# Decay factors of the dense path: rows copied by small DMAs instead of two half-tile matrix products

## The chip, the core and the metric

The kernel runs on one core of one Trainium2 chip. The metric is the device time of one execution in microseconds (us). TensorE (PE) does the matrix products, VectorE (DVE), ScalarE (ACT) and GpSimd (POOL) the elementwise work, SyncE (SP) issues nearly all DMAs.

## The reference, cut to what matters

The input x (8 x 1024 x 512) goes through two residual blocks. The first adds a layer norm, a projection and a depooled context. The second is gated linear attention with a dense path (gates gk1) and a path routed to one of 4 experts (gates gk2), 8 heads of 64:

```python
gk1 = (log_sigmoid(x @ Wg1a @ Wg1b + bg1) / 16).reshape(B, L, H, DK)
gk2 = (log_sigmoid(x @ Wg2a @ Wg2b + bg2) / 16).reshape(B, L, H, DK)
def chunk_gla(q, k, v, gk, C=64):      # chunks of 64 tokens
    g = cumsum(gk, within the chunk); g_last = g[:, -1]
    qg = q * exp(g); kg = k * exp(-g)
    o_intra = tril(qg @ kg.T) @ v
    chunk_kv = (k * exp(g_last - g)).T @ v
    decay = exp(g_last)
    S = S * decay + chunk_kv           # state, chunk after chunk
    o = o_intra + qg @ S_before
```

What the change concerns is `decay`: for each chunk, head and key channel the exponential of the sum of the gates over the 64 tokens.

## The kernel before, in words

The 8192 tokens are cut into 64 tiles of 128 tokens. A tile is treated as two halves of 64 tokens, that is two chunks, but with one cumulative sum that is counted from the middle of the tile: the matrix `cum_mat` has -1/16 for the second half's tokens at or before a row, and +1/16 for the first half's tokens after it. `e1p` and `e1m` are exp(+G) and exp(-G) of that sum G for the dense path. The recurrent `state` has 5 slots per pair of heads: slot 0 is the dense path, slots 1 to 4 the experts. It is scaled twice per tile, by the decay of the previous tile's second half times that of this tile's first half (`dec_first`, one multiplication by POOL, L485).

Each engine runs its own program, written out by hand: `step(i, u)`, 66 times, the middle ones in a hardware loop of two steps. Step i works on three tiles at once: a = i (depooling, input projection, x1), b = i-1 (gates, q, k, v, exponentials, transposes) and c = i-2 (attention, state, output projection). Nothing schedules the work but this order and the semaphores: `at(engine, s["name"], tile)` makes an engine wait until the named event has happened for that tile.

The decay factors are made in step b thus. After the 12 products of the input projection (`w_made`) and the wait for `silu_made`, PE makes four products into bank 2 (L893 to L900): two 0/1 weight matrices of 128 x 10 (`half_r` for the dense gates, `z2_half` for the routed ones; 10 = two halves x 5 slots) against the rounded gates `gate_hi` and their rests `gate_lo`, all accumulated into one 10 x 512 block. `half_r` has its entries in slot 0 only, `z2_half` in slots 1 to 4. Then ACT takes the exponential of the 10 rows into `dec_rows` (L646), PE transposes them in four pieces (L924), ACT copies the 128 x 40 result into `dec` (L658), DVE forms `dec_first` (L1296) and POOL scales `state` (L485). `dec_rows` lies in the first rows of `k1`, which is free once POOL has made `kt1` (L462).

What stands around it, in PE's order: the four products (L898, L899), 16 small products `kvd` (L905), the transpose of `e2p` (waits for DVE's `kv1_added`, L1262), of `kt2`, of `e1p`, of `kt1` (waits for DVE's `state_added`, L1273, among others), the transpose of the decay rows (L924), of `o_n` and of `x1` (both wait for `x1_made`, L1280), then the attention and output products and, at the head of the next step, the `low` products.

SP's order in a step is: load of the context, load of x, then the broadcast of one row of `depool` to all partitions (`depool_last`, L338), then the store of the output. POOL writes `resid` (L478), which is the same memory as `e1m`, and DVE needs it for x1 (L1280).

Of the kernel before, what the change touches and what calls it, by code (L numbers as in the profile page):

```python
# [26 lines left out]
P = 128  # L27
# [19 lines left out]
def xattn_ffn(nc, x, ctx_in, lens, w_in, b_in, g_res, g_init, wq, wk, wv, wqa, wqb, wka, wkb,  # L47
# [14 lines left out]
    with stack:  # L62
# [3 lines left out]
        def sem(name):  # L66
# [86 lines left out]
        half_r = sb("half_r", [P, 2, SLOTS], F32R)  # L153
        z2_half = sb("z2_half", [P, 2, SLOTS], F32R)
# [19 lines left out]
        dec = sb("dec", [P, 2, 2, PAIRS, SLOTS])  # L174
        dec_first = sb("dec_first", [P, 2, PAIRS, SLOTS])
        kt1 = sb("kt1", [P, 2, D])
        kt2 = sb("kt2", [P, D])
        dec_rows = k1[0:2 * SLOTS, :]
# [62 lines left out]
            gt1_made gt2_made dec_made dec_rowed dec_turned gt1_exped gt2_exped dec_exped dec_kept  # L241
# [25 lines left out]
        def summed(eng, tile, parts=2 * NE + 1):  # L267

            eng.wait_ge(s["o_sum"], (2 * NE + 1) * tile + parts)

# [25 lines left out]
        def _(sp):  # L296
# [35 lines left out]
            def step(i, u):  # L332
                if not isinstance(i, int) or i + 1 < NT:
                    load_ctx(i + 1, 1 - u)
                    load_x(i + 1, 1 - u)
                if live(i):
                    at(sp, s["dep_copied"], i)
                    sp.dma_start(depool_last[:, :], depool[P - 1:P, :].unsqueeze(1).to_broadcast([1, P, D])).then_inc(s["dep_moved"], 16)  # L338
# [16 lines left out]
        def _(pool):  # L355
# [72 lines left out]
            def step(i, u):  # L428
# [44 lines left out]
                if live(a):  # L473
                    at(pool, s["dep_copied"], a)
                    at(pool, s["kt1_made"], a - 1)
                    at(pool, s["x1_made"], a - 1)
# [16 lines left out]
        def _(act):  # L493
# [53 lines left out]
            def step(i, u):  # L547
# [59 lines left out]
                if live(b):  # L607
# [20 lines left out]
                    sc.activation(sig[:, :], sig[:, :], ACT.Exp, scale=-1.0).then_inc(s["sig_made"], 1)  # L628
                if live(c):
# [13 lines left out]
                if live(b):  # L643
                    at(act, s["dec_made"], b)
                    at(act, s["kt1_made"], b)
                    sc.activation(dec_rows, bank[2][0:2 * SLOTS, :], ACT.Exp).then_inc(s["dec_rowed"], 1)  # L646
# [11 lines left out]
                    sc.copy(dec[:, pb, :, :, :], bank[2][:, 0:2 * PAIRS * SLOTS].rearrange("p (a j s) -> p j a s", a=PAIRS, j=2))\  # L658
                        .then_inc(s["dec_exped"], 1)
# [17 lines left out]
        def _(pe):  # L677
# [60 lines left out]
            def step(i, u):  # L738
# [155 lines left out]
                if live(b):  # L894
                    at(pe, s["silu_made"], b)
                    for z, sums in ((0, half_r), (1, z2_half)):
                        sums = sums[:, :, :].rearrange("p j s -> p (j s)")
                        mm(bank[2][0:2 * SLOTS, :], sums, gate_hi[:, z, :], start=(z == 0), stop=False)  # L898
                        last = mm(bank[2][0:2 * SLOTS, :], sums, gate_lo[:, z, :], start=False, stop=(z == 1))  # L899
                    last.then_inc(s["dec_made"], 1)  # L900
# [7 lines left out]
                if live(b):  # L908
# [12 lines left out]
                    at(pe, s["dec_rowed"], b)  # L921
                    turn(4, kt1[:, pb]).then_inc(s["k1_turned"], 1)
                    for k in range(KC):
                        last = te.transpose(bank[2][:, 2 * SLOTS * k:2 * SLOTS * (k + 1)], dec_rows[:, k * P:(k + 1) * P],  # L924
                                            ident[0:2 * SLOTS, 0:2 * SLOTS])
# [30 lines left out]
        def _(dve):  # L956
# [59 lines left out]
            for sums in (half_r, z2_half):  # L1016
                then(ve.tensor_scalar(sums[:, :, :], keep[:, 0:2 * SLOTS].rearrange("p (j s) -> p j s", j=2), 0.0, None, ALU.mult))
            then(ve.tensor_copy(half_r[:, :, 0:1], half_z[:, :].unsqueeze(2)))
# [48 lines left out]
            def step(i, u):  # L1067
# [76 lines left out]
                if live(b):  # L1144
                    at(dve, s["z_made"], b)
                    at(dve, s["silu_made"], b - 1)
# [11 lines left out]
                    ve.scalar_tensor_tensor(z2_half[:, :, 1:SLOTS], l_rank[:, :].unsqueeze(1).to_broadcast([P, 2, NE]), l_best[:, 0:1],  # L1158
# [133 lines left out]
                if live(b):  # L1292
                    at(dve, s["dec_exped"], b)
                    at(dve, s["state_first"], b - 2)
                    if live(c):
# [47 lines left out]
```

## Time and profile before

| | us |
|---|---|
| median of 3 runs | 2296.98 (2294.97 to 2298.64) |
| the profiled execution | 2295.77 |
| its span, first to last instruction | 2294.0 |
| PE busy | 2222.4 (97%) |
| DVE busy | 1976.1 (86%) |
| ACT busy | 1326.7 (58%) |
| POOL busy | 1088.6 (47%) |
| granted TensorE clock, mean | 0.987 of full speed |

Times are microseconds unless marked ns. A row of the timeline has the start, the duration, the engine, the line of the kernel, the operation with output and inputs, and in brackets how long the engine had been idle and what released it. Busy times of PE overlap, because products are pipelined: what one product costs in a row of equal ones is the distance from start to start, not its duration. The chain of waits goes back from the last instruction to what released each step.

### The profile page before, as it was taken

What the parts mean: (1) busy time and instruction counts of PE and PEld (TensorE: products, weight loads), DVE (VectorE), ACT (ScalarE), POOL (GpSimd) and SP (SyncE); (2) the same over time, 40 slices, a digit from 0 to 9 for tenths busy, and PEclk for the clock granted to TensorE, in tenths of its full rate; (3) what the DMA queues carried; (4) which work ended last, traced back from release to release, by engine and by line L of the source; (5) the groups of instructions that cost most, each with busy time, mean ns of one, the idle gap of its engine ahead of it and who ended that gap; (6) DMA issues with size and microseconds to landing.
All of it is one profiled execution on the core that took longest, in us unless ns stands there. A gap on an engine that the chain in (4) does not pass through costs nothing.

```text
span 2294.0 us, 48692 instructions
## 1 busy us (share of the span) xinstructions
PE 2222.4 (97%) x15983; PEld 1669.3 (73%) x15983; DVE 1976.1 (86%) x4315; ACT 1326.7 (58%) x2527; POOL 1088.6 (47%) x888
## 2 busy tenths in 40 slices
PE   5499999999999999999999999999999999999997
PEld 3377777777777777777777777777777777777775
DVE  5788988988888888888888898898898898888886
ACT  1465655655655655655665565565565566565563
POOL 4544544444444444544544544454454444444452
PEclk8699999999999999999999999999999999999999
DMA  4233233233233223323323323323323323323320
GB/s 125 42 43 38 34 45 43 27 44 46 25 43 46 26 43 46 27 42 46 27 41 46 28 40 46 32 37 45 40 29 45 46 25 44 46 25 43 46 13 16
DMA packets 45041, 91.10 MB, mean 40 GB/s; under 512 B 9108, under 2 KB 9204, under 8 KB 45016
## 3 DMA queue, kind: packets, MB, share of 16 engines
q1 hardware_dynamic: 39968, 89.20, 31.0%
q10 hardware_dynamic: 5048, 1.59, 0.3%
q8 instruction: 13, 0.21, 0.0%
q14 instruction: 12, 0.10, 0.0%
HBM read 57.22 MB, written 16.78 MB: 32 GB/s over the span
## 4 chain that ended last, share of the span: by engine, by line
PE 95%; DVE 3%; issue 1%; ACTq 0%; ACT 0%; POOL 0%; DMA 0%; DVEq 0%; POOLq 0%
PE pair_r L734 11%; PE pair_r L736 10%; PE pair_r L735 10%; PE pair_a L749 6%; PE pair_a L886 5%; PE pair_o L728 4%; PE pair_o L945 3%; PE pair_r L772 3%; PE pair_r L728 3%; PE pair_o L757 3%; PE pair_o L764 3%; PE pair_o L949 3%; PE pair_o L946 3%; PE pair_a L780 2%; PE pair_o L787 2%; PE pair_o L879 2%
## 5 line engine op out<-in xcount | busy, mean ns | idle before, releaser
L454 POOL TENSOR_TENSOR gate_lo<-gate_l,gate_hi 128x512 fp32r<-128x512 f32 x128 | 163.8, 1301 | 302.2 <-ACT gate_hi L601 302.2
L440 POOL TENSOR_TENSOR rs_a<-var_a,minus_half 128x2 f32<-128x2 f32 x64 | 45.2, 706 | 414.8 <-DVE var_a L1115 414.8
L559 ACT CAST xhat_hi<-pair_o 128x512 fp32r<-128x512 f32 x64 | 37.6, 587 | 234.0 <-PE pair_o L728 234.0
L641 ACT ACTIVATE v_e<-pair_r,onehot_rs 128x512 f32<-128x512 f32 x256 | 155.2, 690 | 15.2 <-PE pair_a L886 15.2
L485 POOL TENSOR_TENSOR state<-state,dec_first 128x1280 f32<-128x1280 f32 x64 | 149.6, 2337 | 9.2 <-DVE dec_first L1296 3.4
L462 POOL TENSOR_TENSOR kt<-k,e1m 128x512 f32<-128x512 f32 x64 | 83.7, 1308 | 136.0 <-ACT e1m L621 136.0
L472 POOL TENSOR_TENSOR o_rs<-o_var,minus_half 128x8 f32<-128x8 f32 x64 | 128.8, 2012 | 6.8
L583 ACT ACTIVATE gate_l<-gate_l 128x1024 f32<-128x1024 f32 x64 | 67.9, 1061 | 109.5 <-DVE gate_l L1148 109.5
L886 PE MATMUL pair_a<-v_e,kt 128*64 128x256 f32 x1024 | 126.4, 389 | 3.5 <-DVE o L1216 3.5
L470 POOL TENSOR_TENSOR o<-o,g_silu 128x512 f32<-128x512 f32 x64 | 81.9, 1280 | 99.3 <-ACT q L633 99.3
L886 PEld LDWEIGHTS pair_a<-v_e,kt 128*64 128x64 f32 x1024 | 68.5, 138 | 79.6 <-issue 48.5
L480 POOL TENSOR_TENSOR rs<-var,minus_half 128x1 f32<-128x1 f32 x64 | 35.9, 560 | 184.3 <-DVE var L1291 184.3
L580 ACT ACTIVATE q<-pair_r,rs 128x512 f32<-128x512 f32 x64 | 44.1, 689 | 119.2 <-PE pair_r L736 119.2
L633 ACT ACTIVATE q<-o 128x512 f32<-128x512 f32 x64 | 40.3, 630 | 122.0 <-DVE e1p L1226 116.7
L734 PE MATMUL pair_r<-w_in_hi,xhat_hi 128*128 128x512 f32 x256 | 108.7, 425 | 0.0
L734 PE MATMUL pair_r<-wv_hi,xn_hi 128*128 128x512 f32 x256 | 108.5, 424 | 0.0
L945 PE MATMUL pair_o<-wo_hi,xhat_hi 128*128 128x512 f32 x256 | 107.3, 419 | 0.7 <-ACT xhat_hi L663 0.7
L734 PE MATMUL pair_r<-wk_hi,xn_hi 128*128 128x512 f32 x256 | 106.4, 416 | 0.0
L734 PE MATMUL pair_r<-wq_hi,xn_hi 128*128 128x512 f32 x256 | 106.4, 416 | 0.0
L1317 DVE TENSOR_TENSOR x_late<-pair_o,x_late 128x512 f32<-128x512 f32 x64 | 44.3, 692 | 70.0 <-PE pair_o L949 70.0
L735 PE MATMUL pair_r<-wv_lo,xn_hi 128*128 128x512 f32 x256 | 101.4, 396 | 0.0
L736 PE MATMUL pair_r<-wv_hi,xn_lo 128*128 128x512 f32 x256 | 101.4, 396 | 0.0
(384 smaller groups left out, 7794.0 us busy)
## 6 DMA issues: line engine op xcount, KB each, us to landing
ctx<-in_ctx SPq DMA_DIRECT2D x64, 512.0 KB, 3.6
xs<-in_x SPq DMA_DIRECT2D x64, 256.0 KB, 3.7
depool_last<-depool SPq DMA_DIRECT2D x64, 256.0 KB, 11.1
out<-x_late SPq DMA_DIRECT2D x64, 256.0 KB, 2.0
ctx<-in_L_xattn_W_in SPq DMA_DIRECT2D x1, 1024.0 KB, 6.7
q<-in_L_ffn_Wq SPq DMA_DIRECT2D x2, 256.0 KB, 7.2
state<-in_L_ffn_Wo SPq DMA_DIRECT2D x4, 128.0 KB, 7.9
b_in_s<-in_L_xattn_b_in ACTq DMA_DIRECT2D x1, 256.0 KB
```

The costliest lines, as they stand in the source:

```text
L454: g.tensor_tensor(gate_lo[:, z, :], gate_l[:, z, :], gate_hi[:, z, :].bitcast(F32), ALU.subtract).then_inc(s[lo], 1)
L462: g.tensor_tensor(kt1[:, pb, :], k1[:, :], e1m[:, :], ALU.mult).then_inc(s["kt1_made"], 1)
L472: g.tensor_tensor(o_rs[:, :], o_var[:, :], minus_half[:, :], ALU.pow).then_inc(s["o_rs_made"], 1)
L485: g.tensor_tensor(state[:, :, :, :], state[:, :, :, :], dec_first[:, pb, :, :].unsqueeze(3).to_broadcast([P, PAIRS, SLOTS, DK]), ALU.mult) ...
L641: last = sc.mul(v_e[:, e, :], bank[3][:, :], onehot_rs[:, e:e + 1])
L728: last = te.transpose(bank[bk][:, k * P:(k + 1) * P], src[:, k * P:(k + 1) * P], ident[:, :])
L734: mm(dst, x_hi[:, k, :], w_hi[:, k, :], start=(k == 0), stop=False)
L735: mm(dst, x_hi[:, k, :], w_lo[:, k, :], start=False, stop=False)
L736: return mm(dst, x_lo[:, k, :], w_hi[:, k, :], start=False, stop=(k == KC - 1))
L749: last = mm(pair_a[:, j, pr * P:(pr + 1) * P], kt[rows(j), pr, :], qt[rows(j), pr, :], start=first and pr == 0, stop=not first, skip_group ...
L886: last = mm(bank[bk][rows(j), which * NE * DK:(which + 1) * NE * DK], kt2[:, hd], v_e[:, :, hd], start=True, stop=True)
L945: mm(bank[2][:, :], o_t_hi[:, k, :], wo_hi[:, k, :], start=(k == 0), stop=False)
```

## The change

For the dense path the gate sums are no longer made by products. The sum over a half is already in G: at the last token (row 127) G is minus or plus the sum over the second half, so row 127 of `e1m` is the decay factor of the second half up to an inversion; row 0 of `e1m` has the sum over the first half without its first token, and the missing factor is made from the gate of token 0. So:

- PE makes two products instead of four, for the routed gates alone, into 8 rows (`z2_half` loses its slot 0, `half_r` is gone, and so are three small DVE instructions of the prologue).
- ACT gets one more exponential per tile, of row 0 of `gate_l`, 1 x 512, after the last exponential of `sig` (semaphore `lead_made`).
- SP gets three DMAs per tile of one row of 512 numbers each into rows 8, 9 and 10 of `dec_rows`: rows 0 and 127 of `e1m`, row 0 of `gate_l` (semaphore `dense_in`). It waits for `kt1_made` and `lead_made` first.
- PE transposes 11 rows instead of 10. ACT copies the result in three pieces (128 x 32, 128 x 8 and 128 x 4, the last into `dec_lead`). DVE inverts the second half's four columns and multiplies the first half's four by `dec_lead`, ahead of `dec_first` (semaphore `dec_ratio`).
- `dense_in` is waited for by PE ahead of the transpose of `kt1`, by POOL ahead of `resid`, which overwrites `e1m`, and by DVE ahead of the next write of `gate_l`.

PE's program inside the loop, from the last product of the input projection to the transpose of `x1`. Before:

```order
L736 MATMUL pair_r<-w_in_hi,xhat_lo 128x512
L898 MATMUL pair_o<-gate_hi,half_r 10x512 [waits silu_made]
L899 MATMUL pair_o<-gate_lo,half_r 10x512
L898 MATMUL pair_o<-gate_hi,z_half 10x512
L899 MATMUL pair_o<-gate_lo,z_half 10x512
L905 MATMUL pair_o<-v,kt 64x64 [waits dep_copied]
L905 MATMUL pair_o<-v,kt 64x64 x7
L728 MATMUL pair_a<-ident,e2p 128x128 [waits kv1_added,qt2_made]
...
L728 MATMUL pair_o<-ident,kt 128x128 [waits dep_copied,dec_rowed,state_added,kt1_made]
L728 MATMUL pair_o<-ident,kt 128x128 x3
L924 MATMUL pair_o<-ident,k 128x10 x4
```

With the change (between the rows shown, the transposes of `kt2` and `e1p` are left out in both):

```order
L754 MATMUL pair_r<-w_in_hi,xhat_lo 128x512
L915 MATMUL pair_o<-gate_hi,z_half 8x512 [waits silu_made]
L916 MATMUL pair_o<-gate_lo,z_half 8x512
L921 MATMUL pair_o<-v,kt 64x64 [waits dep_copied]
L921 MATMUL pair_o<-v,kt 64x64 x7
L746 MATMUL pair_a<-ident,e2p 128x128 [waits kv1_added,qt2_made]
...
L746 MATMUL pair_o<-ident,kt 128x128 [waits dec_rowed,dep_copied,dense_in,state_added,kt1_made]
L746 MATMUL pair_o<-ident,kt 128x128 x3
L941 MATMUL pair_o<-ident,k 128x11 x4
```

Two products of 512 columns are gone ahead of `kvd`, and one wait (`dense_in`) has joined those ahead of the transpose of `kt1`.

SP's program for one step inside the loop. Before:

```order
L322 DMA ctx<-in_ctx 128x1024
L316 DMA xs<-in_x 128x512 [waits resid_made]
L338 DMA depool_last<-depool 128x1x512 [waits dep_copied]
L341 DMA out<-x_late 128x512 [waits res_made]
```

With the change (`k` is the memory of `dec_rows`):

```order
L329 DMA ctx<-in_ctx 128x1024
L323 DMA xs<-in_x 128x512 [waits resid_made]
L346 DMA k<-e1m 1x16x32 [waits lead_made,kt1_made]
L347 DMA k<-e1m 1x16x32
L348 DMA k<-gate_l 1x16x32
L351 DMA depool_last<-depool 128x1x512 [waits dep_copied]
L354 DMA out<-x_late 128x512 [waits res_made]
```

The three row copies stand between the loads and the broadcast of the `depool` row; each row goes in 16 pieces of 32 numbers.

The diff, cut to its core:

```diff
-        half_r = sb("half_r", [P, 2, SLOTS], F32R)
-        z2_half = sb("z2_half", [P, 2, SLOTS], F32R)
+        z2_half = sb("z2_half", [P, 2, NE], F32R)
...
+        dec_lead = sb("dec_lead", [P, PAIRS])
-        dec_rows = k1[0:2 * SLOTS, :]
+        ROUTED = 2 * NE
+        ROWS = ROUTED + 3
+        dec_rows = k1[0:ROWS, :]
...
+        def dense_rows(eng, tile):
+
+            if not isinstance(tile, int) or 0 <= tile < NT:
+                eng.wait_ge(s["dense_in"], 48 * tile + 48)
... (SP)
+                if live(i - 1):
+                    at(sp, s["kt1_made"], i - 1)
+                    at(sp, s["lead_made"], i - 1)
+                    sp.dma_start(dec_rows[ROUTED:ROUTED + 1, :], e1m[0:1, :]).then_inc(s["dense_in"], 16)
+                    sp.dma_start(dec_rows[ROUTED + 1:ROUTED + 2, :], e1m[P - 1:P, :]).then_inc(s["dense_in"], 16)
+                    sp.dma_start(dec_rows[ROUTED + 2:ROUTED + 3, :], gate_l[0:1, 0, :]).then_inc(s["dense_in"], 16)
... (POOL, ahead of resid)
+                    dense_rows(pool, a - 1)
... (ACT)
+                    at(act, s["l_lo1_made"], b)
+                    sc.activation(gate_l[0:1, 0, :], gate_l[0:1, 0, :], ACT.Exp, scale=1.0 / NORMALIZER).then_inc(s["lead_made"], 1)
...
-                    sc.activation(dec_rows, bank[2][0:2 * SLOTS, :], ACT.Exp).then_inc(s["dec_rowed"], 1)
+                    sc.activation(dec_rows[0:ROUTED, :], bank[2][0:ROUTED, :], ACT.Exp).then_inc(s["dec_rowed"], 1)
...
-                    sc.copy(dec[:, pb, :, :, :], bank[2][:, 0:2 * PAIRS * SLOTS].rearrange("p (a j s) -> p j a s", a=PAIRS, j=2))\
-                        .then_inc(s["dec_exped"], 1)
+                    turned = bank[2][:, 0:PAIRS * ROWS].rearrange("p (a r) -> p a r", a=PAIRS)
+                    sc.copy(dec[:, pb, :, :, 1:SLOTS], turned[:, :, 0:ROUTED].rearrange("p a (j e) -> p j a e", j=2))
+                    sc.copy(dec[:, pb, :, :, 0], turned[:, :, ROUTED:ROUTED + 2].rearrange("p a j -> p j a"))
+                    sc.copy(dec_lead[:, :], turned[:, :, ROUTED + 2]).then_inc(s["dec_exped"], 1)
... (PE)
-                    for z, sums in ((0, half_r), (1, z2_half)):
-                        sums = sums[:, :, :].rearrange("p j s -> p (j s)")
-                        mm(bank[2][0:2 * SLOTS, :], sums, gate_hi[:, z, :], start=(z == 0), stop=False)
-                        last = mm(bank[2][0:2 * SLOTS, :], sums, gate_lo[:, z, :], start=False, stop=(z == 1))
-                    last.then_inc(s["dec_made"], 1)
+                    sums = z2_half[:, :, :].rearrange("p j e -> p (j e)")
+                    mm(bank[2][0:ROUTED, :], sums, gate_hi[:, 1, :], start=True, stop=False)
+                    mm(bank[2][0:ROUTED, :], sums, gate_lo[:, 1, :], start=False, stop=True).then_inc(s["dec_made"], 1)
...
+                    dense_rows(pe, b)
                     turn(4, kt1[:, pb]).then_inc(s["k1_turned"], 1)
... (DVE: prologue, ahead of gate_l, ahead of dec_first)
-            for sums in (half_r, z2_half):
-                then(ve.tensor_scalar(sums[:, :, :], keep[:, 0:2 * SLOTS].rearrange("p (j s) -> p j s", j=2), 0.0, None, ALU.mult))
-            then(ve.tensor_copy(half_r[:, :, 0:1], half_z[:, :].unsqueeze(2)))
...
+                    dense_rows(dve, b - 1)
...
+                    ve.reciprocal(dec[:, pb, 1, :, 0], dec[:, pb, 1, :, 0]).then_inc(s["dec_ratio"], 1)
+                    ve.tensor_tensor(dec[:, pb, 0, :, 0], dec[:, pb, 0, :, 0], dec_lead[:, :], ALU.mult).then_inc(s["dec_ratio"], 1)
+                    dve.wait_ge(s["dec_ratio"], 2 * b + 2)
```

## Rows read from the trace of the kernel before

**Rows 1.** The page: busy time of the engines, and the chain of waits by engine.

```profile
PE 2222.4 (97%) x15983; PEld 1669.3 (73%) x15983; DVE 1976.1 (86%) x4315; ACT 1326.7 (58%) x2527; POOL 1088.6 (47%) x888
...
PE 95%; DVE 3%; issue 1%; ACTq 0%; ACT 0%; POOL 0%; DMA 0%; DVEq 0%; POOLq 0%
```

**Rows 2.** Stretches of one step each: busy time, granted clock (PEclk), DMA share.

```profile
1146.38:1180.43 34.05, 33.98 (x249) 25.57 (x247) 30.04 (x66) 20.44 (x39) 16.32 (x13) 1.00 0.31 38
1180.43:1214.63 34.20, 34.20 (x250) 25.87 (x249) 29.93 (x66) 20.44 (x39) 16.32 (x13) 1.00 0.32 39
```

**Rows 3.** Timeline of PE, first of these steps: start, duration, line, operation.

```profile
1171.58 0.39 PE L898 MATMUL pair_o<-gate_hi,half_r 128*10 128x512 f32 x1
...
1172.04 0.39 PE L898 MATMUL pair_o<-gate_hi,z_half 128*10 128x512 f32 x1
...
1173.20 0.66 PE L728 MATMUL pair_a<-ident,e2p 128*128 128x128 f32 x4
...
1174.57 0.60 PE L728 MATMUL pair_o<-ident,kt 128*128 128x128 f32 x4
```

**Rows 4.** Timeline of DVE: the first step, then two rows of the second.

```profile
1171.89 0.67 DVE L1262 TENSOR_TENSOR state<-state,pair_a 128x512 f32<-128x512 f32 x1
...
1173.32 0.42 DVE L1273 TENSOR_TENSOR state<-state,pair_o 128x256 f32<-128x256 f32 x1
...
1205.80 0.68 DVE L1262 TENSOR_TENSOR state<-state,pair_a 128x512 f32<-128x512 f32 x1
...
1207.71 0.74 DVE L1280 SCALAR_TENSOR_TENSOR x<-pair_r,rs_a,e1m 128x512 f32<-128x512 f32 x1
```

**Rows 5.** Timeline of PE, the same transpose in the second step and in the last full one.

```profile
1207.26 0.66 PE L728 MATMUL pair_a<-ident,e2p 128*128 128x128 f32 x4
...
2263.55 0.63 PE L728 MATMUL pair_a<-ident,e2p 128*128 128x128 f32 x4 [2.36 <-DVE state L1262]
```

**Rows 6.** Timeline of DVE, the instruction that released it.

```profile
2262.74 0.67 DVE L1262 TENSOR_TENSOR state<-state,pair_a 128x512 f32<-128x512 f32 x1
```

**Rows 7.** Groups by line, ACT and DVE: busy, mean ns, idle before and releaser.

```profile
L646 ACT ACTIVATE k<-pair_o 10x512 f32<-10x512 f32 x64 | 37.6, 587 | 91.6 <-PE pair_o L899 91.6
...
L658 ACT COPY dec<-pair_o 128x40 f32<-128x40 f32 x64 | 12.3, 193 | 5.6
...
L1296 DVE SCALAR_TENSOR_TENSOR dec_first<-dec,keep 128x20 f32<-128x20 f32 x63 | 15.1, 239 | 22.4 <-ACT dec L658 22.4
```

**Rows 8.** Timeline of ACT: ahead of the output products, and behind the exponentials.

```profile
1176.13 0.59 ACT L663 CAST xhat_hi<-pair_r 128x512 fp32r<-128x512 f32 x1 [0.39 <-PE pair_r L728]
...
1198.91 0.65 ACT L628 ACTIVATE x<-x 128x512 f32<-128x512 f32 x1
1201.35 0.63 ACT L633 ACTIVATE q<-o 128x512 f32<-128x512 f32 x1 [1.79 <-DVE e1p L1226]
```

**Rows 9.** Timeline of POOL and SP, second step.

```profile
1198.15 1.30 POOL L462 TENSOR_TENSOR kt<-k,e1m 128x512 f32<-128x512 f32 x1 [2.12 <-ACT e1m L621]
...
1205.44 1.30 POOL L478 TENSOR_TENSOR e1m<-depool,xs 128x512 f32<-128x512 f32 x1
...
1205.31 0.49 SPq L338 DMA_DIRECT2D depool_last<-depool  x1
```

**Rows 10.** The page: DMA issues, size of each, median us from issue to landing.

```profile
xs<-in_x SPq DMA_DIRECT2D x64, 256.0 KB, 3.7
depool_last<-depool SPq DMA_DIRECT2D x64, 256.0 KB, 11.1
out<-x_late SPq DMA_DIRECT2D x64, 256.0 KB, 2.0
```

**Rows 11.** Timeline of DVE in the prologue, around the instructions that go.

```profile
52.24 0.17 DVE L1017 TENSOR_SCALAR half_r<-keep 128x10 fp32r<-128x10 f32 x1
...
52.86 0.68 DVE L1023 TENSOR_TENSOR ctx<-ctx,pair_z 128x512 f32<-128x512 f32 x1
```

More of the change, by code:

```diff
@@ L240, in xattn_ffn @@
             same_made same_used
-            gt1_made gt2_made dec_made dec_rowed dec_turned gt1_exped gt2_exped dec_exped dec_kept
+            gt1_made gt2_made dec_made dec_rowed lead_made dense_in dec_ratio dec_turned gt1_exped gt2_exped dec_exped dec_kept
             qt1_made qt2_made k2d_made kt1_made kt2_made
@@ L921, in step @@
                     at(pe, s["dec_rowed"], b)
+                    dense_rows(pe, b)
                     turn(4, kt1[:, pb]).then_inc(s["k1_turned"], 1)
                     for k in range(KC):
-                        last = te.transpose(bank[2][:, 2 * SLOTS * k:2 * SLOTS * (k + 1)], dec_rows[:, k * P:(k + 1) * P],
-                                            ident[0:2 * SLOTS, 0:2 * SLOTS])
+                        last = te.transpose(bank[2][:, ROWS * k:ROWS * (k + 1)], dec_rows[:, k * P:(k + 1) * P],
+                                            ident[0:ROWS, 0:ROWS])
                     last.then_inc(s["dec_turned"], 1)
@@ L1157, in step @@
                     at(dve, s["dec_made"], b - 1)
-                    ve.scalar_tensor_tensor(z2_half[:, :, 1:SLOTS], l_rank[:, :].unsqueeze(1).to_broadcast([P, 2, NE]), l_best[:, 0:1],
+                    ve.scalar_tensor_tensor(z2_half[:, :, :], l_rank[:, :].unsqueeze(1).to_broadcast([P, 2, NE]), l_best[:, 0:1],
                                             half_z[:, :].unsqueeze(2).to_broadcast([P, 2, NE]), ALU.is_equal, ALU.mult)
```

## The prediction, made before the changed kernel had run

> **What bounds the kernel now.** I read the page first. PE is busy for 97% of the span and the chain of waits lies on PE for 95% [rows 1], so an instruction taken from PE counts unless another engine is as late. Then I cut the span into steps. Two steps in a row, from the first `low` product to the next, last 34.05 and 34.20 us; PE is busy for 33.98 and 34.20 us of that at full clock, DVE for 30.04 and 29.93, ACT for 20.44 and POOL for 16.32 [rows 2]. The reader is to see two things: PE has no hole, and DVE has only 4 us of holes. Since DVE starts its step when PE has made the `low` products, and PE later waits for DVE, the question is how far DVE is ahead of PE at the places behind the change. That is read by laying the two timelines side by side (next part).
>
> **What is removed.** Two of the four products of 512 columns. The first of the dense pair starts at 1171.58, the first of the routed pair at 1172.04 [rows 3]: 0.46 us for two. PE is full there, so everything behind it on PE can start 0.46 us earlier. The two that stay go from 10 to 8 output rows; they still pass 512 columns each, and I change nothing for that. There are 64 tiles. In the last one PE stood 2.36 us behind the products waiting for DVE's `kv1_added` [rows 5], so it gains nothing: 63 x 0.46 = 29.0 us.
>
> In the prologue three small DVE instructions go; they stand one behind the other from 52.24, each waiting for the one before, and the next large one starts at 52.86 [rows 11]: 0.62 us. I count 0.6 us.
>
> **What could catch up with PE.** Each wait behind the products has a lead of DVE over PE, end of the DVE instruction to start of the PE one:
> - `kv1_added`: 1171.89 + 0.67 = 1172.56 against 1173.20 [rows 3, 4], 0.64 us; in the other parity 1205.80 + 0.68 = 1206.48 against 1207.26 [rows 4, 5], 0.78 us. The shortest lead that this pair of instructions can have is shown by the last tile, where PE did wait: 2262.74 + 0.67 = 2263.41 to 2263.55 [rows 5, 6], 0.14 us. So with 0.46 taken off, 0.18 and 0.32 us are left, 0.04 and 0.18 more than needed. It fits, barely.
> - `state_added`: 1173.74 against 1174.57 [rows 3, 4], 0.83 - 0.46 = 0.37 us left.
> So I expect PE to keep its whole 0.46 us in nearly all tiles, and take 1 us off the sum for the half of the tiles that has 0.04 us to spare (32 tiles by 0.03). ACT's copies behind the transposes start at PE's transposes and move forward with them; `x1_made` is needed two transposes later still.
>
> **What is added, engine by engine.**
> - ACT, exponential of one row of 512: the nearest row is the exponential of 10 x 512, 587 ns [rows 7]; 128 x 512 takes 0.65 [rows 8], so the number of rows matters little. It stands between 1199.56, where L628 ends, and 1201.35, where L633 starts after 1.79 us of idling for DVE's `e1p` [rows 8]. Hidden; without that cover 0.59 us on ACT.
> - ACT, three copies instead of one of 193 ns [rows 7]: between nothing (the first is smaller than before) and 2 x 0.19 = 0.39 us more; I take 0.39. Behind it ACT stood idle for 0.39 us, waiting for PE's transpose [rows 8]. Hidden, just. Each 0.1 us beyond that would push `xhat_hi`, for which the output products wait, and cost up to 6 us in all, if these had no lead.
> - DVE, an inversion and a product of 128 x 4, and a wait for both: the nearest row is `dec_first` itself, 239 ns for 128 x 20 [rows 7]. Two such are 0.48 us, nothing at all the other bound; I take 0.4. DVE stood idle for 22.4 us in 63 times ahead of `dec_first`, waiting for ACT [rows 7], and in the steps it has 4 us of holes in all [rows 2], which lie around this place: I take the pair as hidden; without a hole it would be 0.4 x 63 = 25 us. POOL's scaling of the state starts some 0.4 us later and has nothing behind it.
> - DVE, one wait ahead of `gate_l`, for rows that landed in the step before: the nearest row for a wait is the 0.14 us from DVE to PE [rows 5, 6], zero is the other end. I take 0, since the instruction ahead of it is a long one.
> - PE, four transposes of 11 instead of 10 rows: nothing. POOL and PE get one wait each for the DMAs: behind POOL's stand `resid` and the norm factor of x1, for which DVE waits; behind PE's, the rest of its step.
> - SP: `kt1` is made at 1198.15 + 1.30 = 1199.45 [rows 9], and the new ACT row at about 1199.56 + 0.59 = 1200.15. SP then issues three DMAs at about 0.5 us each, as L338 takes 0.49 [rows 9], the last at 1201.2. A landing takes 2.0 us for `out`, 3.7 for `xs`, 11.1 for `depool_last` [rows 10]. The three carry 2 KB each against 256 KB, so I take the low end, 2.0 us, and both other values as bounds: 1203.2, or 1204.9, or 1212.3. POOL needs them at 1205.44 [rows 9], PE at 1174.57 + 34.05 - 0.46 = 1208.16 [rows 2, 3]. By the first two nothing waits. Behind them on SP stands `depool_last`, due at 1205.31 [rows 9], when SP has long been free.
>
> Of such copies the Trainium skill has a rule that speaks against the change: its page "DMA: Bandwidth & Descriptors", section "Specifications", names 512 bytes as the least for full rate, since below it a write becomes a read and a write. The rows here go in pieces of 128 bytes. No row of the trace of before shows a copy of that kind; if the rule doubled the landing to an estimated 4 us, POOL would still find the rows in time, and only rival C, below, would get a better chance by it.
>
> **The sum.** From the profiled execution's 2295.77: - 29.0 - 0.6 + 1.0 = 2267.2 us. The median of the runs shown is 1.2 us above the profiled one, so I forecast 2296.98 - 28.6 = 2268.4 us.
>
> **Rivals.**
> - B, DVE becomes the bound. For it speaks that its lead at `kv1_added` shrinks to 0.04 us more than needed in one parity [rows 3 to 6], and that DVE starts each step behind PE's `low` products, so that it can't run ahead on its own. If the added waits, or a slower run of DVE beside a POOL instruction that has moved, make its part up to there 0.1 to 0.4 us longer, PE loses 0.0 to 0.36 in one parity and 0.0 to 0.22 in the other; with 0.3 us it is 0.26 and 0.12, mean 0.19, times 63 = 12 us less: 2280 us. Against it: nothing heavy is added in that part.
> - C, slower, the DMAs land late. The place is POOL's `resid`, which overwrites `e1m` and so must wait for the row copies; DVE needs it for x1. DVE takes it at 1207.71 [rows 4] and POOL needs 1.30 us [rows 9], so it can start as late as 1206.4: a landing up to 1206.4 - 1201.2 = 5.2 us costs nothing. Each us more is a us per tile, and from 5.2 + 0.46 = 5.7 us on, the kernel is slower than before. With the 11.1 us of `depool_last`, the one DMA here that reads a single partition [rows 10], it would be 5.9 x 63 = 372 us more, less the 28.6: about 2640 us. For it speaks that these copies read a single partition as well; against it that `depool_last` moves 128 rows of 2 KB out of it and these one row each.
> - D, nothing changes: the products lay beside something as long, as the 16 small `kvd` products waiting for `dep_copied`. Then 2297 us. Against it stand the leads above; all were longer than 0.46 us.
>
> **How the numbers follow.** My forecast holds with 0.75, and by itself spans 2265 (no loss, 1 us more from the prologue) to 2272 (0.05 us lost per tile). B has 0.13 (2272 to 2284), C 0.07, D 0.05. The range of 2264 to 2282 takes in the forecast and nearly all of B; it leaves out C and D. A measurement of this kernel can tell 0.2%, 4.6 us, from no change: faster is A and B, 0.88; same is D, 0.05; slower is C, 0.07.
>
> **What would show it.** In the profile of the changed kernel: two steps last 33.6 and 33.75 us; PE is still at 97% and DVE's share rises to 87 or 88% with the same work plus 0.3 us per tile; PE's wait for `kv1_added` stays below 0.1 us; the row copies land within 4 us of their issue and before POOL's `resid`; ACT's idle time ahead of the square of `o` falls by about 0.6 us per tile and nothing on PE moves for it. The forecast is wrong if steps last over 33.8 us, if POOL waits for a DMA ahead of `resid`, or if PE's idle time ahead of a transpose grows.

## The result and the profile after

The changed kernel takes 2271.16 us (median of 4 runs, 2265.91 to 2271.72) against 2297.28 us for the kernel before beside it: a ratio of 0.988 with a 95% interval of 0.9868 to 0.9893, 26.1 us less. The forecast was 2268.4 us, in a range of 2264 to 2282. The profiled execution took 2271.72 us, its span is 2270.0 us, 24.0 us under the 2294.0 of before.

The page of the changed kernel, busy time of the engines and the chain of waits by engine, which answers to [rows 1]:

```profile
PE 2197.9 (97%) x15855; PEld 1662.0 (73%) x15855; DVE 1988.9 (88%) x4440; ACT 1364.6 (60%) x2719; POOL 1089.4 (48%) x888
...
PE 95%; DVE 3%; issue 0%; ACTq 0%; POOL 0%; ACT 0%; DMA 0%; POOLq 0%; DVEq 0%
```

PE has 128 matmuls less (2 x 64) and 24.5 us less busy time, and still holds the chain. DVE and ACT have more to do. The stretches of two steps (columns as in [rows 2]: busy time and count of PE, PEld, DVE, ACT, POOL, granted clock, DMA share, GB/s):

```profile
1165.57:1199.15 33.58, 33.58 (x246) 25.54 (x245) 30.14 (x68) 21.03 (x42) 16.34 (x13) 1.00 0.33 39
1199.15:1232.89 33.74, 33.66 (x246) 25.55 (x245) 30.22 (x68) 21.03 (x42) 16.34 (x13) 1.00 0.33 39
```

Each step is 0.45 or 0.47 us shorter (means of the two parities, 34.05 to 33.60 and 34.20 to 33.73), as two products are. From the first `low` product to that of the last tile, 63 steps, the time fell from 2144.60 to 2115.77 us, 28.8 us; the prediction had 29.0. At the first `low` product 0.24 us had been gained. What is missing to 24.0 lies behind the loop, from the last `low` product to the end:

```profile
2209.14:2270.00 60.86, 47.92 (x338) 35.57 (x336) 35.09 (x70) 20.25 (x39) 14.19 (x10) 0.86 0.06 15
```

The same stretch of the kernel before:

```profile
2238.20:2294.00 55.80, 43.85 (x340) 32.11 (x338) 34.77 (x68) 19.60 (x36) 14.21 (x10) 0.93 0.05 16
```

It is 5.1 us longer with two matmuls fewer, and the mean granted clock is 0.86 there instead of 0.93: TensorE went to 1.2 GHz twice, for 6.8 us from 2235.7 and for 10.2 us from 2256.2, against once for 6.8 us before. Both times PE had just waited for DVE, in steps 64 and 65:

```profile
2234.49 0.63 PE L746 MATMUL pair_a<-ident,e2p 128*128 128x128 f32 x4 [2.82 <-DVE state L1277]
...
2255.10 2.68 PE L904 MATMUL pair_a<-v_e,kt 128*64 128x256 f32 x16 [3.51 <-DVE o L1231]
```

Where DVE stands against PE, in the first of the two steps and (last two rows) in the second (timeline: start, duration, engine, line):

```profile
1190.75 0.39 PE L915 MATMUL pair_o<-gate_hi,z_half 128*8 128x512 f32 x1
...
1190.95 0.68 DVE L1277 TENSOR_TENSOR state<-state,pair_a 128x512 f32<-128x512 f32 x1
...
1190.98 0.40 PE L916 MATMUL pair_o<-gate_lo,z_half 128*8 128x512 f32 x1
...
1191.92 0.66 PE L746 MATMUL pair_a<-ident,e2p 128*128 128x128 f32 x4
...
1224.82 0.68 DVE L1277 TENSOR_TENSOR state<-state,pair_a 128x512 f32<-128x512 f32 x1
...
1225.66 0.66 PE L746 MATMUL pair_a<-ident,e2p 128*128 128x128 f32 x4
```

`kv1_added` is up at 1191.63, 0.29 us ahead of the transpose that needs it; in the second step at 1225.50, 0.16 us ahead. Before, these leads were 0.64 and 0.78 us [rows 3 to 5], the longer step first, and 0.14 us is the least they can be [rows 5, 6]. DVE has nearly caught up with PE. The order of the two steps takes a correction: the first stretch of [rows 2] begins and the second ends 0.15 us behind a first `low` product, which stand at

```profile
1146.23 0.28 PE L734 MATMUL pair_z<-low_hi,xn_hi 128*128 128x260 f32 x1
...
1180.43 0.28 PE L734 MATMUL pair_z<-low_hi,xn_hi 128*128 128x260 f32 x1
...
1214.48 0.28 PE L734 MATMUL pair_z<-low_hi,xn_hi 128*128 128x260 f32 x1
```

so there the step of 34.20 us comes first and that of 34.05 second. The lead of 0.64 belongs to the step of 34.20 us, as 0.16 does to that of 33.74.

What was added, ACT and DVE grouped by line (busy, mean ns, idle before and what ended it), to be read beside [rows 7]:

```profile
L649 ACT ACTIVATE q<-o 128x512 f32<-128x512 f32 x64 | 40.4, 631 | 91.8 <-DVE e1p L1241 86.5 <-DVE o L1231 5.4
...
L644 ACT ACTIVATE gate_l<-gate_l 1x512 f32<-1x512 f32 x64 | 39.3, 614 | 0.0
...
L675 ACT COPY dec<-pair_o 128x32 f32<-128x32 f32 x64 | 11.9, 185 | 6.6 <-PE pair_o L941 0.8
...
L676 ACT COPY dec<-pair_o 128x8 f32<-128x8 f32 x64 | 11.5, 180 | 0.0
...
L1314 DVE SCALAR_TENSOR_TENSOR dec_first<-dec,keep 128x20 f32<-128x20 f32 x63 | 15.1, 240 | 13.0 <-DVE dec L1310 12.9
...
L1309 DVE RECIPROCAL dec<-dec 128x4 f32<-128x4 f32 x64 | 11.3, 176 | 4.0 <-ACT dec_lead L677 3.7
```

One row of 512 costs ACT 614 ns, as much as 128 rows. DVE's idle time ahead of `dec_first`, 22.4 us before, is now 4.0 us ahead of the new pair and 13.0 behind it, the latter spent waiting for the pair's own result. The row copies: SP's timeline in the first step,

```profile
1185.27 0.53 SPq L346 DMA_DIRECT2D k<-e1m  x1
1185.85 0.58 SPq L347 DMA_DIRECT2D k<-e1m  x1
1186.48 0.58 SPq L348 DMA_DIRECT2D k<-gate_l  x1
```

and the row on their landing among the DMA issues, as in [rows 10]:

```profile
k<-e1m SPq DMA_DIRECT2D x128, 2.0 KB, 1.7
```

The last is issued 20.9 us into this step (21.0 on average) and lands 1.7 us later, at 1188.2; POOL's `resid` starts at 1190.68, 2.5 us after.

### The profile page after: what moved, and what is told of

Its sections match the earlier page's. It is cut to its first block, busy times and chain, and to the rows that moved or that the text cites. A ratio compares the mean times of both kernels' runs of the same rounds, so it can differ in the third digit from the quotient of the medians.

```text
span 2270.0 us, 49193 instructions
## 1 busy us (share of the span) xinstructions
PE 2197.9 (97%) x15855; PEld 1662.0 (73%) x15855; DVE 1988.9 (88%) x4440; ACT 1364.6 (60%) x2719; POOL 1089.4 (48%) x888
## 4 chain that ended last, share of the span: by engine, by line
PE 95%; DVE 3%; issue 0%; ACTq 0%; POOL 0%; ACT 0%; DMA 0%; POOLq 0%; DVEq 0%
PE pair_r L752 11%; PE pair_r L754 10%; PE pair_r L753 10%; PE pair_a L767 6%; PE pair_a L904 5%; PE pair_o L746 4%; PE pair_o L962 3%; PE pair_r L790 3%; PE pair_r L746 3%; PE pair_o L775 3%; PE pair_o L782 3%; PE pair_o L963 3%; PE pair_o L966 3%; PE pair_a L798 3%; PE pair_o L805 2%; PE pair_o L897 2%
## 5 line engine op out<-in xcount | busy, mean ns | idle before, releaser
L963 PE MATMUL pair_o<-wo_lo,xhat_hi 128*128 128x512 f32 x256 | 102.0, 398 | 0.0
```

Of the source, the lines that this page charges most:

```text
L963: mm(bank[2][:, :], o_t_hi[:, k, :], wo_lo[:, k, :], start=False, stop=False)
```

## The experiments

Four questions: does the whole gain come from the two products and do the additions cost nothing; is `kv1_added` what binds next; how late may the row copies be; what happened behind the loop. "Steps" are from `low` product to `low` product, mean of each parity over 55 steps; "63 steps" is the time from the first to the last of them, and "behind them" the time from the last one to the end. These three are from the one profiled execution, which can lie some us off the median of all (only_drop: 2263.63 us, hi_order: 2258.8).

| kernel | median us | ratio to before (95%) | steps us | 63 steps | behind them |
|---|---|---|---|---|---|
| before | 2297.3 to 2298.6 | 1 | 34.05, 34.20 | 2144.6 | 55.8 |
| changed | 2271.16 | 0.988 (0.9868-0.9893) | 33.60, 33.73 | 2115.8 | 60.8 |
| only_drop | 2267.94 | 0.9877 (0.9863-0.9892) | 33.59, 33.74 | 2115.7 | 55.0 |
| only_add | 2295.59 | 0.9994 (0.9985-1.0003) | 34.06, 34.20 | 2145.2 | 55.7 |
| hi_only | 2260.78 | 0.9851 (0.9837-0.9865) | 33.41, 33.70 | 2108.7 | 57.8 |
| cut_w | 2259.19 | 0.9837 (0.9822-0.9851) | 33.41, 33.70 | 2107.8 | 62.2 |
| late_silu | 2269.35 | 0.9877 (0.9858-0.9895) | 33.60, 33.74 | 2117.2 | 57.4 |
| late_qt2 | 2289.02 | 0.9962 (0.995-0.9975) | 33.84, 34.14 | 2137.1 | 57.8 |
| late_kt2 | 2327.65 | 1.0136 (1.0118-1.0155) | 34.50, 34.80 | 2176.8 | 55.5 |
| warm_after | 2265.69 | 0.9858 (0.9843-0.9873) | 33.60, 33.74 | 2116.1 | 55.1 |
| warm_before | 2296.36 | 0.999 (0.9981-0.9999) | 34.05, 34.20 | 2144.5 | 56.8 |
| order_only | 2265.44 | 0.986 (0.9845-0.9875) | 33.60, 33.74 | 2116.2 | 54.7 |
| hi_order | 2255.8 | 0.9817 (0.9803-0.983) | 33.39, 33.66 | 2106.7 | 57.4 |
| hi_order_warm | 2255.35 | 0.9817 (0.9804-0.9831) | 33.38, 33.66 | 2106.3 | 56.3 |

**One half of the change at a time.** The products dropped and nothing added (in the kernel before; the dense path then decays by the routed gates' sum):

```diff
-                    for z, sums in ((0, half_r), (1, z2_half)):
+                    for z, sums in ((1, z2_half),):
...
-                        mm(bank[2][0:2 * SLOTS, :], sums, gate_hi[:, z, :], start=(z == 0), stop=False)
+                        mm(bank[2][0:2 * SLOTS, :], sums, gate_hi[:, z, :], start=True, stop=False)
...
-            then(ve.tensor_copy(half_r[:, :, 0:1], half_z[:, :].unsqueeze(2)))
+            then(ve.tensor_copy(z2_half[:, :, 0:1], half_z[:, :].unsqueeze(2)))
```

> The kernel before with the dense pair of half-tile products left out and nothing put in their place: slot 0 of z2_half carries the routed gates' sum, so the dense path decays by the routed gates and the output differs from the reference. Theory 1 (the gain is two products of 512 columns on a full PE, and all that the change adds lies beside other work): steps last the same 33.60 and 33.73 us as in the changed kernel, total 2268 to 2273 us, no more than 2 us from the changed kernel. Rival (the added row copies, ACT and DVE instructions cost something too): this one is clearly below the changed kernel, by 0.1 us per tile = 6 us or more, under 2265 us.

And everything added, with four products (in the changed kernel, ahead of the two that are left):

```diff
+                    mm(bank[2][0:ROUTED, :], sums, gate_hi[:, 0, :], start=True, stop=False)
+                    mm(bank[2][0:ROUTED, :], sums, gate_lo[:, 0, :], start=False, stop=True)
```

> The changed kernel with two more products of 512 columns put back ahead of the two routed ones (they write the same bank, which the routed ones then start anew), so PE has its four products again and all additions of the change are in. Theory 1: as the kernel before, less some 0.3 us of prologue: steps of 34.05 and 34.20 us, 2295 to 2298 us. Rival (additions cost): over 2300 us.

Two steps of only_drop, then of only_add:

```profile
1163.32:1196.90 33.58, 33.58 (x246) 25.54 (x245) 29.82 (x66) 20.42 (x39) 16.28 (x13) 1.00 0.33 39
1196.90:1230.64 33.74, 33.67 (x246) 25.55 (x245) 29.97 (x66) 20.42 (x39) 16.32 (x13) 1.00 0.32 39
```

```profile
1180.07:1214.13 34.06, 34.06 (x249) 25.72 (x247) 30.25 (x68) 21.03 (x42) 16.34 (x13) 1.00 0.32 39
1214.13:1248.33 34.20, 34.12 (x249) 25.72 (x247) 30.32 (x68) 21.04 (x42) 16.34 (x13) 1.00 0.32 39
```

only_drop has the changed kernel's steps to 0.01 us with 0.3 us less work on DVE and 0.6 less on ACT per step; only_add has those of before with that work in. So in the loop the gain is the two products alone and the additions cost nothing. The totals agree for only_add (0.9994, an interval that holds 1); only_drop is 3.2 us under the changed kernel, more than the 2 that were allowed. With the same steps, that lies outside the loop: in the profiles its first `low` product stands 2.2 us sooner, and the part behind the loop is 5.8 us shorter (55.0 against 60.8).

**What binds next.** Two cuts of PE's work ahead of the transpose of `e2p`: one product less, and four less.

```diff
# hi_only
-                    mm(bank[2][0:ROUTED, :], sums, gate_hi[:, 1, :], start=True, stop=False)
-                    mm(bank[2][0:ROUTED, :], sums, gate_lo[:, 1, :], start=False, stop=True).then_inc(s["dec_made"], 1)
+                    mm(bank[2][0:ROUTED, :], sums, gate_hi[:, 1, :], start=True, stop=True).then_inc(s["dec_made"], 1)
# cut_w
-                        last = times(bank[7][:, :], xhat_hi, xhat_lo, w_in_hi, w_in_lo, k)
+                        mm(bank[7][:, :], xhat_hi[:, k, :], w_in_hi[:, k, :], start=(k == 0), stop=False)
+                        last = mm(bank[7][:, :], xhat_hi[:, k, :], w_in_lo[:, k, :], start=False, stop=(k == KC - 1))
```

> The changed kernel without the gate_lo product of the routed pair (the rest of the gates is left out of the routed decay factors). PE has 0.23 us less ahead of the transpose of e2p, where DVE's kv1_added has a lead of 0.32 us in one parity and 0.18 in the other, and 0.14 is needed. Theory 2 (DVE's kv1_added is next): PE keeps 0.18 of the 0.23 in one parity and 0.04 in the other, mean 0.11, 7 us in all: about 2264 us, steps of 33.42 and 33.70. Rival (PE is still the only bound): 0.23 x 63 = 14.5 us, 2257 us, steps of 33.37 and 33.50.

> The changed kernel without the four products of xhat_lo with w_in_hi in the input projection (the rests of xhat are left out), 0.92 us less on PE ahead of the same place. Theory 2: the floor that DVE sets from the low products to kv1_added holds, steps of 33.42 and 33.71 us, 6 us in all: about 2265 us. Rival (PE only): 58 us, 2213 us. In between it would show how far DVE can come forward by itself.

Two steps of hi_only:

```profile
1161.02:1194.44 33.42, 33.41 (x246) 25.46 (x245) 30.07 (x68) 21.06 (x42) 16.36 (x13) 1.00 0.33 39
1194.44:1228.14 33.70, 33.47 (x246) 25.46 (x245) 30.24 (x68) 21.05 (x42) 16.35 (x13) 1.00 0.33 39
```

Its timeline in the second, the DVE instruction and the transpose of `e2p` that it releases:

```profile
1220.12 0.68 DVE L1276 TENSOR_TENSOR state<-state,pair_a 128x512 f32<-128x512 f32 x1
...
1220.94 0.63 PE L746 MATMUL pair_a<-ident,e2p 128*128 128x128 f32 x4 [0.16 <-DVE state L1276]
```

Two steps of cut_w:

```profile
1157.45:1190.87 33.42, 32.78 (x243) 24.78 (x242) 30.07 (x68) 21.05 (x42) 16.34 (x13) 1.00 0.33 39
1190.87:1224.57 33.70, 32.85 (x243) 24.79 (x242) 30.23 (x68) 21.05 (x42) 16.34 (x13) 1.00 0.33 39
```

And its row among the waits (who waited for whom: us in total, times, longest):

```profile
PE pair_a L746 <- DVE state L1278: 40.1, 63, 2.8
```

Both land on the same steps, 33.41 and 33.70, which were forecast as 33.42 and 33.70 or 33.71 from the leads. In hi_only DVE's instruction ends at 1220.80 and PE starts at 1220.94: the lead is down to the 0.14 us of [rows 5, 6]. In cut_w PE has 0.9 us less to do and stands without work for 0.64 and 0.85 us of the step (33.42 - 32.78, 33.70 - 32.85), waiting 63 times. That is the floor that DVE sets: in the first of these steps it starts on the `low` products' result 1.7 us into the step, and from there to the end of L1278, at 26.1 us, none of its gaps is over 0.18 us. The totals came out lower than forecast by 3 and 6 us, and the steps don't show that. In the profiles the first `low` product of hi_only stands 1.0 us sooner than in the changed kernel and its part behind the loop is 3.0 us shorter; in cut_w these are 3.6 us sooner and 1.3 longer. Of the start little can be read: among kernels with the same prologue as the changed one (93.37 us) the first `low` product stands anywhere between 90.4 and 93.4 us.

**How late the row copies may be.** SP waits for one event more, ahead of the copies (silu, qt2 or kt2, the changed kernel otherwise):

```diff
                     at(sp, s["lead_made"], i - 1)
+                    at(sp, s["silu_made"], i - 1)      # late_qt2: qt2_made, late_kt2: kt2_made
```

> The changed kernel, SP also waits for silu_made (21.4 to 21.7 us into the step) ahead of the three row copies, which are issued 1.8 us later: last issue at about 22.7, landing 1.7 us later at 24.4. POOL's resid stands at 25.1. Theory 3 (the copies have slack up to resid): no change, 2271 us within 2. Rival (what the copies wait for or collide with costs per tile already): over 2275 us.

> The same with the wait for qt2_made (23.5 to 23.8 into the step): last issue at 24.8, landing 26.5, so resid starts 1.4 us late and ends at 27.9, x1 starts 0.7 us late, and the transpose of o_n, which waits for x1_made and has some 0.5 us to spare, is 0.2 us late. Theory 3: 0.2 x 63 = 13 us, about 2284 us (2278 to 2295). Rival (the whole lateness of resid shows): 1.4 x 63 = 88 us, 2359 us.

> The same with the wait for kt2_made (24.2 to 24.5 into the step), another 0.66 us later: now the lateness shows in full. Theory 3: 0.2 + 0.66 = 0.86 us per step, 54 us, about 2325 us, over the 2297 us of the kernel before. Rival: 2401 us.

late_silu has the changed kernel's steps. Two steps of late_qt2:

```profile
1175.90:1209.73 33.83, 33.63 (x247) 25.52 (x245) 29.79 (x68) 21.05 (x42) 16.32 (x13) 1.00 0.33 39
1209.73:1243.85 34.12, 33.67 (x247) 25.52 (x246) 29.91 (x68) 21.05 (x42) 16.33 (x13) 1.00 0.32 39
```

POOL's `resid` in the first of them:

```profile
1202.50 1.28 POOL L493 TENSOR_TENSOR e1m<-depool,xs 128x512 f32<-128x512 f32 x1 [1.57 <-DMA k<-gate_l]
```

And in late_kt2, one chain in a step: POOL waits for the DMA, DVE for POOL, PE for DVE (for DVE the profile names nothing, but it starts 0.09 us after `resid` ends).

```profile
1223.02 1.27 POOL L493 TENSOR_TENSOR e1m<-depool,xs 128x512 f32<-128x512 f32 x1 [2.25 <-DMA k<-gate_l]
...
1224.38 0.75 DVE L1296 SCALAR_TENSOR_TENSOR x<-pair_r,rs_a,e1m 128x512 f32<-128x512 f32 x1 [1.66 <-issue]
...
1225.28 0.63 PE L747 MATMUL pair_r<-ident,q 128*128 128x128 f32 x4 [0.87 <-DVE x L1296]
```

With `resid` 1.5 us late (it starts 26.77 us into the step, mean of both parities) a step is 0.32 us longer (21.3 us in 63 steps; forecast 13), with 2.2 us (27.43) it is 0.99 us longer (61.0; forecast 54). The place is as rival C had it. The price starts when x1 ends less than 0.14 us ahead of the transpose of `o_n`, and from there each us is a us per step: both runs give the same point, 26.77 - 0.32 = 26.45 and 27.43 - 0.99 = 26.44 us for the start of `resid`. I had put the spare of x1 at 0.5 us for all steps; it is 28.61 - 27.94 - 0.14 = 0.53 us in one parity and 28.74 - 28.22 - 0.14 = 0.38 in the other, and the landing came a quarter of a us later than the 26.5 reckoned.

**Behind the loop.** Twelve products that nobody reads, in step 64 ahead of the transpose of `e2p` and in step 65 ahead of the state products, in both kernels:

```diff
+                if isinstance(i, int) and i == NT:
+                    for k in range(KC):
+                        times(bank[7][:, :], xhat_hi, xhat_lo, w_in_hi, w_in_lo, k)
...
+                if isinstance(i, int) and i == NT + 1:
+                    for k in range(KC):
+                        times(bank[0][:, :], xn_hi, xn_lo, w_in_hi, w_in_lo, k)
```

> The changed kernel with 12 products of 512 columns that nobody reads put into each of two waits of PE behind the loop: ahead of the transpose of e2p in step 64 (PE idle 2.8 us) and ahead of the state products in step 65 (idle 3.5 us). Theory 4 (the changed kernel lost some 5 us behind the last loop step because TensorE's clock fell to half there, 2235.7 to 2242.5 and 2256.2 to 2266.4): the clock stays full, about 2266 us. Rival (the 5 us are work that came with the change, as the copies waited for in the last tile): no change, 2271 us.

> The kernel before with the same two groups of products. There the clock was at half from 2279.9 to 2286.7 only. Theory 4: 2 us less, about 2295 us, so that the difference between the two kernels with warm tails is 29 us. Rival: the difference stays at 26 us.

From the last `low` product to the end (stretch and columns as above), of warm_after, then of warm_before:

```profile
2209.32:2264.40 55.08, 46.68 (x362) 34.89 (x360) 34.86 (x70) 20.21 (x39) 14.23 (x10) 1.00 0.06 16
```

```profile
2236.30:2293.20 56.90, 48.48 (x364) 36.20 (x362) 34.68 (x68) 19.60 (x36) 14.21 (x10) 0.96 0.05 15
```

With 24 products more, warm_after does this stretch 5.8 us faster than the changed kernel, at a granted clock of 1.00 instead of 0.86, and its median is 5.5 us lower. So the 5 us were the clock, not work that came with the change; only_add, with all additions in, has 55.7 us here too. warm_before gained 2.0 us of 2298.36 in the median, as forecast, though in its profile the clock fell again late (0.96) and that stretch is 1.0 us longer than before, while the first `low` product stands 1.8 us sooner (91.79 against 93.61). So this profile doesn't show the gain where it was forecast, and where the 2 us of the medians come from stays open. Between the two kernels with these products lie 30.7 us; 29 was forecast.

**The order behind it.** PE transposes `kt2` and `e1p` ahead of `e2p`, and ACT copies them in that order; alone, on hi_only, and on hi_only with the two groups of twelve products. PE's part of the edit:

```diff
-                    at(pe, s["qt2_made"], b)
-                    at(pe, s["kv1_added"], b - 1)
-                    turn(5, e2p).then_inc(s["q2_turned"], 1)
                     at(pe, s["kt2_made"], b)
                     at(pe, s["gt1_exped"], b)
                     turn(0, kt2).then_inc(s["k2_turned"], 1)
                     at(pe, s["qt1_made"], b)
                     at(pe, s["v_copied"], b)
                     turn(3, e1p).then_inc(s["q1_turned"], 1)
+                    at(pe, s["qt2_made"], b)
+                    at(pe, s["kv1_added"], b - 1)
+                    turn(5, e2p).then_inc(s["q2_turned"], 1)
```

> The changed kernel with PE's transposes of kt2 and e1p ahead of that of e2p, and ACT's three copies of them in the same new order, so that the wait for kv1_added comes 0.87 us later in PE's program. Theory 2 (with the change alone kv1_added still has 0.04 us more than it needs): the wait didn't bind, so nothing is gained, steps of 33.60 and 33.73 us, 2266 to 2272 us. Rival (PE lost something there already): steps shorter by 0.03 us or more.

> The kernel hi_only (the rests of the routed gates left out of the routed decay factors, one product of 512 columns less) in this new order. Theory 2: hi_only lost 0.12 of its 0.23 us per step to kv1_added, which now has 0.8 us of lead; next is state_added, which leaves 0.22 us in one parity and 0.08 in the other, so 0.06 us is lost in one: steps of 33.37 and 33.56, 5.5 us below hi_only, 2255 to 2257 us. Rival (the floor is DVE's own work, wherever PE waits): the same 33.41 and 33.70 us as hi_only, 2261 us.

> hi_order with the two groups of 12 products that nobody reads in the waits of steps 64 and 65. Theory 4: another 4 to 5 us less than hi_order, from the tail alone, 2250 to 2252 us. Rival: as hi_order.

order_only has the changed kernel's steps: the wait did not bind there. Its median is 5.7 us lower all the same. In its profile the part behind the last `low` product takes 54.69 us at a clock of 0.97:

```profile
2207.81:2262.50 54.69, 43.06 (x338) 31.48 (x336) 34.81 (x70) 20.29 (x39) 14.19 (x10) 0.97 0.06 16
```

and the timeline of PE has, in the last tile:

```profile
2231.88 0.66 PE L746 MATMUL pair_z<-ident,kt 128*128 128x128 f32 x4 [1.54 <-DVE kt L1261]
```

In the last tile PE now waits 1.54 us where it waited 2.82, and the clock stays up until 2250.8. That 6.1 of the 7.5 us between the two spans lie there fits the clock again. That the shorter gap is the reason is not shown, and only_drop speaks against it: there PE waits 2.8 us in that place, as in the changed kernel, and the clock stays up until 2250.7 all the same.

hi_order is faster than hi_only by 5.0 us, near the 5.5 forecast, but not for the reason forecast. Its steps:

```profile
1160.59:1193.98 33.39, 33.39 (x245) 25.43 (x244) 30.07 (x68) 21.04 (x42) 16.35 (x13) 1.00 0.32 39
1193.98:1227.65 33.67, 33.59 (x246) 25.43 (x244) 30.23 (x68) 21.03 (x42) 16.34 (x13) 1.00 0.33 39
```

The floor of `kv1_added` did give way, but by 0.03 and 0.04 us per step, 2.1 us in 63 steps where 5.5 were forecast: `state_added` follows so closely that it takes most back. In the slower parity DVE's L1288 ends on average 27.55 us into the step and the transpose of `kt1` starts at 27.75, 0.20 us later and not 0.14. The other 3 us of the medians aren't in the steps. hi_order_warm is not faster than hi_order: its clock fell all the same, from 2245.7, and theory 4 doesn't hold as "these products keep the clock up" in general.

The fastest kernels are thus hi_order and hi_order_warm, 2255.8 and 2255.35 us, 15 us under the changed kernel; but they leave the rests of the routed gates out of the decay factors. Of those that compute what the changed kernel computes, order_only (2265.44) and warm_after (2265.69) beat both kernels.

## Why the prediction was right, and where a term was off

- The bound and the gain: PE full, two products of 0.46 us, 63 steps. Measured 28.8 us over the 63 steps against 29.0, and steps of 33.60 and 33.73 against the 33.6 and 33.75 forecast. only_drop and only_add show that this is all there is in the loop.
- The loss of 1 us to `kv1_added` can't be seen, and this term of the sum had little behind it, since by the prediction's own leads 0.04 us were to spare. The leads left were forecast as 0.18 and 0.32 us and measured as 0.16 and 0.29, the shorter one 0.02 above the least. hi_only shows that the next 0.23 us of PE bring 0.11.
- Rival B's smallest case doesn't follow: with DVE 0.1 us longer and 0.04 us to spare, PE would lose 0.06 in one parity, not 0.0. And the span of 2265 to 2272 us that the forecast gives itself comes to 2266.4 and 2270.6 by the terms in its brackets.
- ACT's row: forecast 0.59 us in a hole of 1.79; it took 0.61, and the hole fell to 1.30. Hidden. Over all tiles the idle time ahead of the square of `o` fell from 122.0 to 91.8 us, 0.47 us per tile where 0.6 was forecast.
- ACT's three copies: forecast as 0.39 us more in a hole of 0.39. This term was too dear: the second and third start 0.08 and 0.05 us after the one before, 0.1 us in all.
- DVE's pair with its wait: forecast 0.4 us, in a hole. The pair lies in the hole (idle time ahead of L1309 and L1314 4.0 and 13.0 us in all, 22.4 before), and `dec_first` and POOL's scaling of the state start as long after the `low` products as before, 29.6 and 30.0 us, though PE's transposes come 0.46 us sooner.
- The row copies: forecast 2.0 us of landing, 1.7 measured, no wait behind them in the loop. Rival C had the right place, and its spare of 5.2 us of landing was close: from the last issue at 21.0 us to 26.45, the point that the two late kernels give, are 5.5 us. C took DVE's start on x1 as the limit and left out that x1 itself had half a us to spare.
- The rule of the Trainium skill weighed there, page "DMA: Bandwidth & Descriptors", section "Specifications", that writes below 512 bytes are read first: the row copies in pieces of 128 bytes landed in 1.7 us, where `out` takes 2.2 and `xs` 3.7 in the same profile. No slowness by that rule shows in a landing.
- The prologue: 0.6 us forecast. DVE's first large instruction came 0.53 us earlier (52.33 against 52.86), but only 0.24 us were left at the first `low` product. With 3 us between the starts of kernels with one and the same prologue, neither number can confirm this term.
- What the sum lacked: a term for the part behind the loop. It took the last tile as gaining nothing; in the profiled execution this part lost 5 us, through a term that the prediction did not have at all, TensorE's clock in the last two steps. That is more than the difference between 2268.4 forecast and 2271.16 measured; the one of four runs in which the mean clock was 0.989 instead of 0.985 or 0.986 took 2265.91. The measured median lies 2.8 us above the forecast, inside a range that was not drawn for this loss.
- One of its signs of being wrong came true by the letter: PE's idle time ahead of a transpose grew, but in the last two steps alone: ahead of that of `e2p` from 2.36 to 2.82 us, which is the 0.46 us that PE came sooner to a place where DVE decides, and ahead of that of `o_n` from 0.5 to 1.0 us. In the loop no such wait grew.

## What to carry to other kernels

Where one engine is full and the others follow it, take an instruction from it and then ask, wait by wait, by how much the others lead; that difference, less the shortest lead ever seen between the two instructions (here 0.14 us), is what may still be saved before the next cut stops paying. Work moved to engines with holes costs nothing as long as it fits the hole, and a copy that has microseconds to land may go by DMA, but the point from which it is late should be worked out to the last consumer. Of a few microseconds outside the loop, look at the granted clock first, and take more than one execution: here it moved the end by 5 us either way, and no edit tried here controls it reliably.

## What the runs showed of the hardware that was not expected

DVE's multiplication of `o` by `o_rs` (128 x 512, both in SBUF) has a different duration depending on when POOL adds `resid`; the changed kernel and late_kt2 differ in nothing but the wait that delays the row copies and with them `resid`. Groups by line, of the kernel before, of the changed one, and of late_kt2 (busy, mean ns):

```profile
L1268 DVE TENSOR_TENSOR q<-o,o_rs 128x512 f32<-128x512 f32 x64 | 55.9, 873 | 0.0
```

```profile
L1283 DVE TENSOR_TENSOR q<-o,o_rs 128x512 f32<-128x512 f32 x64 | 61.1, 954 | 0.4 <-POOL o_rs L485 0.4
```

```profile
L1284 DVE TENSOR_TENSOR q<-o,o_rs 128x512 f32<-128x512 f32 x64 | 43.4, 678 | 0.0
```

In late_kt2 POOL stands idle at that time and the multiplication takes 678 ns; with `resid` beside it, it takes 873 in the kernel before, and 954 in the changed one, where `resid` starts 0.1 us later and so ends later. The Trainium skill states this on its page "SBUF — State Buffer", section "Who interferes with whom": a DVE instruction with two SBUF inputs contends with a GpSimd instruction that reads SBUF. The runs agree, with 0.2 to 0.28 us here. It cost nothing in this change, but `state_added`, which is next to bind, comes 0.10 us later in the changed kernel than in only_drop (27.28 against 27.18 us into the step).

The other is the clock at the end. In the changed kernel it was at 1.2 GHz for 17 us of the last 35, after PE had waited 2.8 us in one place and 3.5 in another. With the same two waits it was there for 3.4 us and the last microsecond in only_drop, and for 10.2 us in late_silu; with waits of 3.1 and 3.5 us hi_only had 10.2, with 1.5 and 3.5 us order_only had 3.4. And identical executions of the changed kernel differ by 5.8 us with mean clocks of 0.989 and 0.985 or 0.986. What decides it in a given run the runs here don't tell.
